# Four graph layers: one-hot columns built in pairs, and a block's messages summed by GpSimd

## The diff under test

Columns are laid out in pairs: `soh` and `mv` hold two neighbouring columns in their last index, and `numbers` holds each number twice. VectorE reads two neighbouring keys, or two weight parts, where it read one of them doubled, so the doubling copies are gone in the first pass; ScalarE writes the weight parts in the paired order. TensorE reads every second element. The width of the high one-hot is 25 in place of 26. TensorE reads a block's own features where they lie, except in the last block. The accumulating transfer is replaced by four GpSimd additions per block, each as soon as its piece of `sent` is there. The gathers on the GpSimd queue follow one another without copies in between.

```diff
-HI = 26
+HI = NB
...
-            nc.gpsimd.iota(k["numbers"][:, :], [[1, P]], base=0, channel_multiplier=0,
+            nc.gpsimd.iota(k["numbers"][:, :, :], [[1, P], [0, 2]], base=0, channel_multiplier=0,
...
-        fld = l.sb("fld", [P, 8, 2 * NJ * COLS], BF16)
-        bits = [l.sb(f"bits{i}", [P, 2, 18, 2], BF16) for i in range(2)]
-        parts = [l.sb(f"parts{i}", [P, 18, 6, 2], BF16) for i in range(2)]
-        soh = [l.sb(f"soh{i}", [P, 18, P], BF16) for i in range(2)]
-        mv = [l.sb(f"mv{i}", [P, 18, 7, HI], BF16) for i in range(2)]
+        keys, pairs = l.sb("keys", [P, 2, 2 * NJ * COLS], BF16), l.sb("pairs", [P, NJ * COLS, 6, 2], BF16)
+        picked = [(l.sb(f"keys{i}", [P, 2, 18], BF16), l.sb(f"parts{i}", [P, 9, 6, 2], BF16)) for i in range(2)]
+        soh = [l.sb(f"soh{i}", [P, 9, P, 2], BF16) for i in range(2)]
+        mv = [l.sb(f"mv{i}", [P, 9, 7, HI, 2], BF16) for i in range(2)]
...
+        group_of = lambda b: [g for g, (j0, j1) in enumerate(GROUPS) if j0 <= b // 2 < j1][0]
+        in_place = lambda v: isinstance(v, int) and v < NB - 1
...
+        by_pairs = lambda tile: tile.rearrange("p q (c two) -> p q c two", two=2)
+        part_of = lambda i, at, n: pairs[:, at // 2:(at + n) // 2, 2 * i:2 * i + 2, :].rearrange("p c q two -> p q c two")
...
-            def double(w, b, o):
...
                 pool.wait_ge(s["onehot"], 4 * w + (o + 1))
-                one = cols(fld, b, lo, n)[:, :, :, None].to_broadcast([P, 8, n, 2])
-                for out, in_ in ((bits[o % 2][:, :, 0:n, :], one[:, 0:2, :, :]),
-                                 (parts[o % 2][:, 0:n, :, :].rearrange("p n q two -> p q n two"), one[:, 2:8, :, :])):
...
             def message(v):
-                pool.wait_ge(s["added"], NG * v + NG + 1)
-                if v:
-                    pool.wait_ge(s["summed"], 32 * v)
-                pool.dma_start(k["passed"][:, 0:NG - 1, :].rearrange("p g n -> p (g n)"), sent[v % 1][:, 0:3 * 512],
-                               accum_op=ALU.add).then_inc(s["summed"], 16)
-                pool.dma_start(k["passed"][0:F, NG - 1, 0:P], sent[v % 1][0:F, 3 * 512:3 * 512 + P],
-                               accum_op=ALU.add).then_inc(s["summed"], 16)
+                for g in range(NG):
+                    m, n = (P, 512) if g < NG - 1 else (F, P)
+                    pool.wait_ge(s["added"], NG * v + (g + 2))
+                    if v:
+                        pool.wait_ge(s["summed"], NG * (v - 1) + (g + 1))
+                    part = k["passed"][0:m, g, 0:n]
+                    nc.gpsimd.tensor_tensor(part, part, sent[v % 1][0:m, 512 * g:512 * g + n], ALU.add).then_inc(s["summed"], 1)
 
...
             def first(r):
...
+                    weights(r, 0, 0)
+                if again(r):
...
+                else:
                     gather(2, 5, 7)
-                double(r * NB, 0, 2)
...
+                    gather(3, 7, 11)
                     gather(4, 11, 13)
...
             def step(r, b, par):
                 w = r * NB + b
-                weights(r, b, par)
+                if again(r) or closing(b):
+                    weights(r, b, par)
...
-                for o in range(2 if isinstance(w, int) else 1, 4):
-                    double(w, b, o)
-                if not (isinstance(b, int) and b == NB - 1):
-                    double(w + 1, b + 1, 0)
-                    if isinstance(w, int):
-                        double(w + 1, b + 1, 1)
-                if isinstance(w, int):
+                else:
                     message(b - 1)
...
-                nc.scalar.activation(fld[:, 2:4, at:at + n], ps[:, SIM:SIM + 2, 0:n], ACT.Copy).then_inc(s["rounded"], 1)
+                    act.wait_ge(s["onehot"], 4 * NB * r + 2)
+                nc.scalar.activation(part_of(0, at, n), by_pairs(ps[:, SIM:SIM + 2, 0:n]), ACT.Copy).then_inc(s["rounded"], 1)
...
             def send(v, g):
                 m, n = (P, 512) if g < NG - 1 else (F, P)
                 act.wait_ge(s["propped"], NC * v + (2 * NC + 1 + min(2 * g + 2, NC)))
-                if 1 <= v < BYSUM and g == 0:
-                    act.wait_ge(s["summed"], 32 * v)
+                if 1 <= v < BYSUM:
+                    act.wait_ge(s["summed"], NG * (v - 1) + (g + 1))
...
-                c(nc.vector.tensor_scalar(fld[:, 0, at:at + n], qt[:, 0:n], MAGIC, -MAGIC, ALU.add, ALU.add))
-                c(nc.vector.scalar_tensor_tensor(fld[:, 1, at:at + n], fld[:, 0, at:at + n], -float(P), rel[:, 0:n], ALU.mult, ALU.add))
+                c(nc.vector.tensor_scalar(keys[:, 0, at:at + n], qt[:, 0:n], MAGIC, -MAGIC, ALU.add, ALU.add))
+                c(nc.vector.scalar_tensor_tensor(keys[:, 1, at:at + n], keys[:, 0, at:at + n], -float(P), rel[:, 0:n], ALU.mult, ALU.add))
...
-                n = OH[o][1] - OH[o][0]
-                b = o % 2
-                halves = lambda tile: tile.rearrange("p n (h two) -> p n h two", two=2)
-                nums = lambda m: k["numbers"][:, 0:m].rearrange("p (h two) -> p h two", two=2)[:, None, :, :].to_broadcast([P, n, m // 2, 2])
-                twice = lambda q, m: bits[b][:, q, 0:n, None, :].to_broadcast([P, n, m // 2, 2])
-                hi = halves(mv[b][:, 0:n, 0, :])
+                lo, n = OH[o][0], OH[o][1] - OH[o][0]
+                b, m = o % 2, n // 2
+                at = w * COLS + lo if isinstance(w, int) else 0
+                of = keys[:, :, at:at + n] if isinstance(w, int) else picked[b][0][:, :, 0:n]
+                of = of.rearrange("p q (c two) -> p q c two", two=2)
+                weight = pairs[:, at // 2:at // 2 + m, :, :] if isinstance(w, int) else picked[b][1][:, 0:m, :, :]
+                nums = lambda count: k["numbers"][:, None, 0:count, :].to_broadcast([P, m, count, 2])
+                each = lambda q, count: of[:, q, :, None, :].to_broadcast([P, m, count, 2])
+                hi = mv[b][:, 0:m, 0, :, :]
                 if part != "mv":
-                    dve.wait_ge(s["doubled"], 8 * w + (2 * o + 1))
+                    if again(r):
+                        dve.wait_ge(s["picked"], 8 * w + (2 * o + 1 - 8 * NB))
                     dve.wait_ge(s["lot"], NL * w + (ENDS[o - 2] + NL if o >= 2 else ENDS[o + 2]))
                 if part == "hi":
-                    nc.vector.tensor_tensor(hi, nums(HI), twice(0, HI), ALU.is_equal).then_inc(s["hot"], 1)
+                    nc.vector.tensor_tensor(hi, nums(HI), each(0, HI), ALU.is_equal).then_inc(s["hot"], 1)
                     return
                 if part == "soh":
-                    nc.vector.tensor_tensor(halves(soh[b][:, 0:n, :]), nums(P), twice(1, P), ALU.is_equal)
+                    nc.vector.tensor_tensor(soh[b][:, 0:m, :, :], nums(P), each(1, P), ALU.is_equal)
                     return
                 dve.wait_ge(s["hot"], 4 * w + r + (o + 1))
-                dve.wait_ge(s["doubled"], 8 * w + (2 * o + 2))
-                six = [P, n, 6, HI // 2, 2]
-                nc.vector.tensor_tensor(mv[b][:, 0:n, 1:7, :].rearrange("p n q (h two) -> p n q h two", two=2),
-                                        hi[:, :, None, :, :].to_broadcast(six),
-                                        parts[b][:, 0:n, :, None, :].to_broadcast(six), ALU.mult).then_inc(s["onehot"], 1)
+                if again(r):
+                    dve.wait_ge(s["picked"], 8 * w + (2 * o + 2 - 8 * NB))
+                else:
+                    dve.wait_ge(s["rounded"], 3 * group_of(w) + 3)
+                six = [P, m, 6, HI, 2]
+                nc.vector.tensor_tensor(mv[b][:, 0:m, 1:7, :, :], hi[:, :, None, :, :].to_broadcast(six),
+                                        weight[:, :, :, None, :].to_broadcast(six), ALU.mult).then_inc(s["onehot"], 1)
 
...
-                            ins = mm(ps[:, two_banks + h, left:left + NB * (f1 - f0)], soh[b][rows, at, :], mv[b][rows, at, f0:f1, 0:NB],
+                            ins = mm(ps[:, two_banks + h, left:left + NB * (f1 - f0)], soh[b][rows, at // 2, :, at % 2], mv[b][rows, at // 2, f0:f1, :, at % 2],
...
-                if g == 0:
-                    pe.wait_ge(s["weights"], 2 * v + 2)
+                if g == 0 and not isinstance(v, int):
+                    pe.wait_ge(s["weights"], 2 * v + (4 - 2 * NB))
+                if g == 0 and closing(v):
+                    pe.wait_ge(s["weights"], 2)
...
-                    ins = mm(ps[:, (ENDSIM[g] if closing(v) else SIM) + i % 2, 0:P * nh], wh_b[par][rows, :], by[rows, P * h0:P * (h0 + nh)], True)
+                    own = whT[rows, v * P:v * P + P] if in_place(v) else wh_b[par][rows, :]
+                    ins = mm(ps[:, (ENDSIM[g] if closing(v) else SIM) + i % 2, 0:P * nh], own, by[rows, P * h0:P * (h0 + nh)], True)
...
-                mm(ps[low:low + F, bank, 0:P * nh], u_b[par][:, :], y[g % 2][:, lo:lo + P * nh], True).then_inc(s["propped"], 1)
+                own = uD[:, v, :] if in_place(v) else u_b[par][:, :]
```

(80 more changed lines are left out.)

## The program it belongs to

```python
h = jnp.maximum(_layernorm(x, axis=-1), 0.0)
# first layer: W, b, coeff, scale are inputs
Wh = h @ W + b
row, col = src, dst
sc = jax.nn.softplus(deg_coeff[0] * edge_weight_n2 + deg_coeff[1])
sim = cosine(Wh[row], Wh[col])
base = edge_weight * sc * (row != col)
prop_pos = segment_sum((base * relu(sim))[:, None] * Wh[col], row)
prop_neg = segment_sum((-base * relu(-sim))[:, None] * Wh[col], row)
x = x + scale * (coeff[0] * prop_pos + coeff[1] * prop_neg + coeff[2] * Wh)
# then three layers that gather by src and sum by dst, over the same edges
```

## Where the time went without the edit

| what | value |
|---|---|
| median time of three runs | 985.44 us |
| the profiled execution, own time | 978.61 us |
| its span | 976.9 us |
| busy in the span: TensorE, VectorE, ScalarE, GpSimd | 830.0, 838.9, 607.8, 202.7 us |
| busy from 200 to 300 us: TensorE, VectorE, ScalarE, GpSimd | 88.9, 96.6, 79.4, 25.6 us |
| granted TensorE clock from 200 to 300 us | 1.00 |
| GpSimd queue (the accumulating transfers and the gathers) | 8192 packets, 25.07 MB |

### Profiler output for the unedited kernel

The page is one execution under the profiler, slowest core; times in us unless marked ns, Lnnn a source line. Parts: engine busy times, 40 slices in busy tenths (PEclk is TensorE's granted clock), DMA queues, the critical chain, the costliest instruction groups (busy, mean ns, idle before and its releaser), DMA issues. The chain is left out here.

```text
span 976.9 us, 33801 instructions
## 1 busy us (share of the span) xinstructions
PE 830.0 (85%) x14318; PEld 584.2 (60%) x14318; DVE 838.9 (86%) x1197; ACT 607.8 (62%) x2095; POOL 202.7 (21%) x376
## 2 busy tenths in 40 slices
PE   1597449899898899889988898869999998998996
PEld 0362435555554555555555555449999998995543
DVE  8975879999998999999999999765756798698995
ACT  0743458788776878778887788628999962011000
POOL 5823832222222223222322223020000000000000
PEclk9789659999999999999999999989999999997998
DMA  8922316766776657776677657799300000884993
GB/s 197 229 67 79 62 55 143 171 166 158 173 177 158 155 137 190 168 175 152 171 176 168 168 137 187 184 354 380 157 2 2 2 1 1 351 324 173 353 419 98
DMA packets 44058, 161.71 MB, mean 166 GB/s; under 512 B 13892, under 2 KB 16534, under 8 KB 40182
## 3 DMA queue, kind: packets, MB, share of 16 engines
q1 hardware_dynamic: 34054, 133.22, 44.1%
q0 software_dynamic: 8192, 25.07, 13.4%
q10 hardware_dynamic: 1648, 1.11, 0.5%
HBM read 76.00 MB, written 63.72 MB: 143 GB/s over the span
## 5 line engine op out<-in xcount | busy, mean ns | idle before, releaser
L1231 PEld LDWEIGHTS b_ps<-b_mv,b_soh 64*128 64x128 bf16 x9600 | 161.0, 95 | 129.6 <-DVE b_mv L1095 67.5
L1231 PE MATMUL b_ps<-b_mv,b_soh 64*128 64x50 bf16 (+1 forms) x9600 | 183.6, 189 | 62.7 <-DVE b_mv L1095 38.3
L1525 PE MATMUL b_ps<-layers_u,layers_c 128*128 128x192 bf16 x2500 | 210.8, 247 | 8.2 <-DVE layers_u L1833 5.8
L1525 PEld LDWEIGHTS b_ps<-layers_u,layers_c 128*128 128x128 bf16 x2500 | 207.6, 98 | 11.3 <-issue 8.0
L964 ACT ACTIVATE b_c_row<-b_ps 128x300 bf16<-128x300 f32 (+1 forms) x275 | 116.9, 425 | 51.9 <-PE b_ps L1231 49.3
L1095 DVE TENSOR_TENSOR b_mv<-b_mv,b_parts 128x2808 bf16<-128x2808 bf16 x100 | 145.9, 1459 | 1.6
L1722 ACT ACTIVATE k_passed<-layers_c 128x128 bf16<-128x128 bf16 x450 | 131.4, 294 | 0.0
L984 ACT ACTIVATE b_pos<-b_ps,k_coef 128x1024 f32<-128x1024 f32 x100 | 92.9, 929 | 60.3 <-PE b_ps L1231 55.6
L1134 DVE TENSOR_TENSOR b_y<-b_sim,b_ps 128x512 f32<-128x512 f32 (+1 forms) x175 | 109.5, 627 | 19.6 <-PE b_ps L1288 11.8
L1090 DVE TENSOR_TENSOR b_soh<-k_numbers,b_bits 128x2304 bf16<-128x2304 bf16 x100 | 122.9, 1229 | 0.0
L1231 PE MATMUL b_ps<-b_unit,b_wh_b 64*128 64x512 f32 (+1 forms) x350 | 98.9, 609 | 11.4 <-ACT b_fld L950 6.7
(11 more groups left out here) (284 smaller groups left out, 1072.6 us busy)
## 6 DMA issues: line engine op xcount, KB each, us to landing
layers_c<-g_blocks SPq DMA_DIRECT2D x25, 1600.0 KB, 9.2
c_blocks<-b_c_row SPq DMA_DIRECT2D x25, 800.0 KB, 3.6
g_blocks<-b_g_row SPq DMA_DIRECT2D x48, 400.0 KB, 5.9
g_blocks<-head_odd SPq DMA_DIRECT2D x48, 400.0 KB, 5.7
layers_c<-c_blocks SPq DMA_DIRECT2D x12, 1600.0 KB, 19.1
k_passed<-b_sent POOLq DMA_DIRECT2D x24, 768.0 KB, 7.0
prep_attr<-in_edge_attr SPq DMA_DIRECT2D x2, 1883.0 KB
prep_attr<-in_edge_attr SPq DMA_DIRECT2D x1, 1876.0 KB
```

The costliest lines, as they stand in the source:

```text
L1231: return nc.tensor.matmul(out, lhsT, rhs, start=start, stop=True, skip_group_check=True)
L1525: return nc.tensor.matmul(out_, lhsT, rhs, start=start, stop=True, skip_group_check=True)
```

## Measured

New time over old: 1.0137, so slower.

With the change the kernel takes 998.76 us, the median of four runs (995.47 to 999.87), beside 983.32 us before: a ratio of 1.0137, interval 1.0103 to 1.0172. It is slower by about 14 us (13.5 us by the ratio, 15.4 us between the medians).

The account below looks back on a forecast made before the run. The prediction took VectorE to bound the node blocks: 976 us after about 9 us of savings, plus 43 for held operations, minus 12 for idle time, about 1007 us. It predicted 1006 us, range 974 to 1030.

Parts of the forecast that it names:

- The size of an addition: GpSimd, per block: an addition of 512 f32 with both inputs in SBUF was estimated at 1.1 us.
- The hold: Node blocks: VectorE stands still while GpSimd's additions read SBUF, 1.8 us per block.
- The term of 43 us: VectorE held by GpSimd's additions at 1.8 us per block, 43 us in 24 blocks.
- Its third piece: Third addition, sent at 365.08 within the product begun at 364.82, holds the next one-hot comparison for 1.1 us.
- the 12 us that VectorE's idle time was to take up: VectorE's own idle time of 0.5 to 0.8 us per block absorbs about 12 us of the 43.
- the 2 us at the end of the stage: End of the stage: the chain holds 11.6 us of accumulating transfer; TensorE mostly had other work, about 2 us saved.
- The narrower one-hot: VectorE's product shrinks from 2808 to 2700 elements; with smaller cuts 0.23 us per block, 5.8 us in 25 blocks.
- the missing copies: GpSimd's doubling copies go, but they ran mostly behind VectorE; no saving of their own was given.
- the 9 it went on with: Savings in the blocks and at the end of the stage, together about 9 us, giving 976 us.
- TensorE's reads of every second element: Strided reads of the paired columns could slow TensorE's weight loads; held for unlikely, and would also end slower.
- The way to the other side: Additions run beside operations reading one SBUF operand, no one-hot is held: 974 us; faster by over 1% given 0.23.

## Looking back

### Why the prediction was right, and where its sum was not

The prediction said: slower, 1006 us. It is slower, by about 14 us to 998.8. The main cause is the one it named. GpSimd's additions read SBUF, and VectorE's comparisons and products with two SBUF inputs stand still meanwhile. With fills that only write in place of the additions, released by the same waits and as long (the sums left out), the kernel takes 959.3 us; the reading costs 39.5 us. With the same additions, three of the four moved to other moments of the block, it takes 972.4 us.

The Trainium skill, SBUF — State Buffer, section Who interferes with whom, has this as a rule: a VectorE instruction with two SBUF inputs contends with a GpSimd instruction that reads SBUF, not with one that only writes it; its section Summary: rules for kernel authors adds that the second one to issue blocks until the first has finished. The traces agree: the product took 2.53 us beside additions and 1.57 us beside fills.

Point by point:

- The size of an addition was put at 1.1 us; it took 1.28 us. The hold was put at 1.8 us per block (0.4 for a comparison, 1.1 for the operation in which the third piece arrives, 0.3 for the fourth). Measured on one block it was 1.55 us (0.33, 0.97 and 0.25), and over the whole block stage VectorE was busy 489.0 us where it was 452.1 with the fills: 37 us, 1.54 per block. The term of 43 us was right in kind and somewhat large. Its third piece was to hold the comparison behind the product; in most blocks the addition began just ahead of the product and held that.
- **The step that failed is the 12 us that VectorE's idle time was to take up.** Nothing was taken up. From the first similarity to ScalarE's table load behind the last block, 37 us of holding made the stage 36.5 us longer (463.6 us with the fills, 500.2 with the additions), and VectorE's idle time in it was 11.6 us with the fills and 11.1 with the additions. (In these two executions 3.0 us more came behind the blocks, where no addition runs, and 1.1 us less ahead of them.) The idle time did shrink against the kernel before, from 23.3 us (482.4 less 459.1 busy) to 11.1 (500.2 less 489.0), but not because holds filled it. Much of it had been waiting for TensorE, which the transfer had made pause, and it went away with the transfer: with the transfer alone left out of the kernel before it is 11.2 us (471.2 less 460.0). Idle time that belongs to what a change removes can't be counted again as room for what it adds.
- **What the transfer cost was missed.** The prediction saw it only at the end of the stage, with 2 us. With it left out of the kernel before, the time falls from 985.0 to 967.7 us, by 17.4 (in the profiled executions the block stage falls by 11.2). It cost that because TensorE's next instructions came late beside it: 12 pauses over 0.6 us, 14.2 us in all, each of which ended 1.2 to 1.6 us after a packet of the instruction queue had landed, and none without the transfer. Of the 2 us at the end of the stage, 1.65 came: from the table load behind the last block to the first product of the next layer it is 28.75 us before (628.46 to 657.21) and 27.10 after (648.61 to 675.71).
- The narrower one-hot was put at 5.8 us in the blocks and the missing copies at nothing; all that the new layout brings, the missing copies included, measured 8.4 us, from 967.7 to 959.3 us between kernels that have neither transfer nor reading additions. With the 2 us for the end of the stage the prediction's savings add up to 7.8 us and not to the 9 it went on with.
- That TensorE's reads of every second element cost little was right: its weight loads for the columns took 94 ns before and 96 after on average, its matmuls of 50 columns 184 and 187, and the paired kernel with fills in place of the additions is the fastest of all.
- The way to the other side that the prediction named, additions that find room beside operations with one SBUF operand and 974 us, exists, but not at the moments at which the pieces arrive: with three of the four additions moved it came out at 972.4 us, with the transfer's cost gone and one comparison per block still held by 0.56 us.

The sum as it should have been: -17.4 for the transfer, -8.4 for the layout, +39.5 for the held reads, 13.7 us. These are steps from one measured kernel to the next, so they add up by construction; what makes them more than arithmetic is where they lie in the block stages of the profiled executions. The transfer's step is 11.2 us there, and VectorE's idle time falls by 12.1. The layout's is 7.6 us, and VectorE's busy time falls by 8.0. The held reads' is 36.5 us, and VectorE's busy time rises by 37.0. That the forecast's -9, +43 and -12 came near is luck: it missed 15 us of gain from the transfer and took off 12 us for room that wasn't there, two errors that cancel.

Open: with the transfer put back into the paired kernel it takes 997.8 us, so there the transfer costs 38.5 us and not 17.4. It has more pauses (18 over 0.6 us, 24.5 us in all, for 12 and 14.2), at the same places of the program and at some more, and VectorE waits 24.6 us for a transposition of TensorE ahead of its product y where it waited 8.8 (150 to 600 us). The granted clock has a part in it: from 155 to 615 us it stood at its lower level (0.50, 1.2 GHz) for 20.4 us in that kernel, 3.4 in the kernel before, 10.2 in the changed one, and never in the four others. Over the stage TensorE was busy 10.2 us more than with the fills, for 4.0 us that the transfer added in the kernel before. Why more refills come late in the paired kernel wasn't tried.

### What to carry to other kernels

Before work is given to GpSimd, look at what VectorE does at the moment at which it will be released: an addition beside an operation that takes one operand from PSUM was free here (y kept its 0.68 us), while one released just ahead of a product from SBUF, or during it, held VectorE by 0.97 to 1.1 us of its 1.28. Three added waits per block were worth 26 us here. An engine's idle time in the old profile has a cause; ask whether the change removes that cause before counting it as room.

### What the runs showed of the hardware

- A bulk transfer can slow TensorE without touching its operands. With 800 KB per block on the GpSimd queue, beside stores that run at the same time, TensorE paused for 0.6 to 2.6 us, at distances that are whole multiples of about 126 matmuls, each time until 1.2 to 1.6 us after a 16 KB packet of its instruction queue had landed; with 288 KB nearly all of it was gone (two pauses, 960.2 us for 997.8).
- A GpSimd addition of 512 f32 per partition with two SBUF inputs took 1.28 us, a fill of 1450 elements 1.31 us.
- The same fill beside VectorE's two-input operations cost them nothing (1.35 us for the comparison, 1.57 us for the product).
- Standing still can cost TensorE a second time, through its clock. From 155 to 615 us the granted clock fell to the lower level for 3.4 us or more nine times in three kernels (three times in the changed one), each time after TensorE had stood still for 1.2 to 2.6 us; most such pauses were not followed by a fall. One such stretch of two blocks had 37.4 us of TensorE's busy time for 35.9 to 36.0 in the others.
